# One transformer block with Sinkhorn attention on 8 cores: patches of image 0 before all weights, identity products in the fill, new order on all engines

**Trace summary.** How to read it: one execution, slowest core, us unless ns; L and a number is a source line. 1 busy time by engine, 2 the same in 40 slices (tenths; PEclk the granted TensorE clock), 3 DMA queues, 4 the chain that set the end, 5 groups by cost and what they waited for, 6 DMA issues and landing times.

```text
span 551.7 us, 13516 instructions; the slowest of 8 cores (543.8 to 551.7 us)
## 1 busy us (share of the span) xinstructions
PE 469.1 (85%) x4800; PEld 297.6 (54%) x4800; DVE 363.1 (66%) x1262; ACT 374.1 (68%) x1465; POOL 130.9 (24%) x208
## 2 busy tenths in 40 slices
PE   0168659989799989999999999899998899868895
PEld 0157424634465547565756676566555455543475
DVE  5035678678688666868985898489957854861150
ACT  1000559785769965979799889687999778854221
POOL 4026259783013400312040212101500200020020
PEclk9989655989899998999999999899999979978999
DMA  4515122021303120123022101210120000000100
GB/s 86 182 45 126 44 67 55 9 60 33 87 2 91 33 58 3 34 66 92 9 84 59 51 18 39 61 38 18 42 66 27 19 2 26 10 18 1 33 14 19
DMA packets 34141, 25.21 MB, mean 46 GB/s; under 512 B 6481, under 2 KB 32346, under 8 KB 34074
## 3 DMA queue, kind: packets, MB, share of 16 engines
q1 hardware_dynamic: 31786, 22.84, 15.1%
q10 hardware_dynamic: 2288, 1.50, 1.3%
HBM read 10.57 MB, written 2.81 MB: 24 GB/s over the span
## 4 chain that ended last, share of the span: by engine, by line
PE 50%; DVE 16%; ACT 12%; DMA 8%; SPq 5%; issue 4%; POOL 3%; DVEq 0%; POOLq 0%; ACTq 0%
PE bank L368 8%; PE bank L348 8%; PE bank L544 5%; PE bank L509 5%; PE bank L381 4%; PE bank L531 4%; ACT G L1611 4%; PE bank L464 4%; PE bank L486 3%; DMA a_spread<-a_rows_dram 3%; ACT PL L1611 2%; SPq L306 2%; ACT bank L1611 2%; DVE neg_r L1987 2%; DMA tok_w_sb<-in_tok_w 2%
## 5 line engine op out<-in xcount | busy, mean ns | idle before, releaser
L1611 ACT ACTIVATE bank<-bank,neg_r 128x274 f32<-128x274 f32 x216 | 100.5, 471 | 39.5 <-DVE neg_r L1987 38.8
L1611 ACT ACTIVATE G<-bank,neg_c 128x274 f32<-128x274 f32 x216 | 102.9, 497 | 20.3 <-DVE neg_c L1987 17.9
L1987 DVE TENSOR_REDUCE neg_c<-bank 128x1 f32<-128x274 f32 x216 | 83.7, 435 | 27.9 <-PE bank L348 25.9
L1987 DVE TENSOR_REDUCE neg_r<-bank 128x1 f32<-128x274 f32 x216 | 85.3, 433 | 20.9 <-PE bank L348 19.7
L1611 ACT ACTIVATE PL<-bank 128x274 f32<-128x274 f32 x216 | 82.9, 444 | 14.0 <-PE bank L348 13.1
L348 PE MATMUL bank<-k_stack,q_stack 96*128 96x274 bf16 (+1 forms) x384 | 82.7, 303 | 9.6 <-DMA k_stack<-log_rest 4.4
L544 PE MATMUL bank<-tok_w_sb,x_sb 128*128 128x192 f32 (+1 forms) x192 | 41.4, 376 | 28.2 <-DMA tok_w_sb<-in_tok_w 25.5
L1467 POOL TENSOR_TENSOR rstd_b<-mv_b,minus_half 128x3 f32<-128x3 f32 x8 | 7.3, 914 | 218.8 <-DVE mv_b L2138 218.8
L348 PEld LDWEIGHTS bank<-k_stack,q_stack 96*128 96x128 bf16 (+1 forms) x384 | 32.1, 101 | 44.3 <-issue 14.2
L1611 ACT ACTIVATION_READ_ACCUMULATOR PL<-bank 128x1 f32 x216 | 54.8, 254 | 0.0
L544 PEld LDWEIGHTS bank<-tok_w_sb,x_sb 128*128 128x128 f32 (+1 forms) x192 | 34.6, 196 | 32.4 <-DMA tok_w_sb<-in_tok_w 25.5
(11 more groups left out here) (184 smaller groups left out, 908.9 us busy)
## 6 DMA issues: line engine op xcount, KB each, us to landing
x_sb<-in_x SPq DMA_DIRECT2D x7, 588.0 KB, 5.2
q_stack<-qk_parts SPq DMA_DIRECT2D x48, 72.0 KB, 2.7
k_stack<-qk_parts SPq DMA_DIRECT2D x42, 72.0 KB, 3.2
a_spread<-a_rows_dram SPq DMA_DIRECT2D x32, 68.5 KB
q_stack<-qk_parts SPq DMA_DIRECT2D x48, 36.0 KB, 2.1
out_tokens<-out_sb SPq DMA_DIRECT2D x8, 192.0 KB
k_stack<-qk_parts SPq DMA_DIRECT2D x42, 36.0 KB, 2.1
a_rows_dram<-a_row SPq DMA_DIRECT2D x8, 137.0 KB, 2.3
```

The costliest lines, as they stand in the source:

```text
L1611: nc.scalar.activation(dst, bank[:, 0:S], ACT.Exp, accum_out=total[:, col:col + 1], **bias).then_inc(freed(job, image), 1)
L1987: nc.vector.tensor_reduce((neg_r, neg_c)[phase][:, col:col + 1], tile[:, 0:S], op=ALU.max, axis=AX_X, negate=True).then_inc(max_ready[phas ...
```

**Starting point.**

| what | value |
|---|---|
| median of 3 runs | 551.39 us (551.01 to 553.92) |
| profiled execution: its own time | 553.44 us |
| span of its slowest core (core 3) | 551.7 us |
| spans of all cores | 543.8 to 551.7 us |
| granted TensorE clock, mean of core 3 | 0.921 |
| busy: TensorE | 469.1 us (85%) |
| busy: ScalarE | 374.1 us (68%) |
| busy: VectorE | 363.1 us (66%) |
| busy: GpSimd | 130.9 us (24%) |
| chain that ended last | PE 50%, DVE 16%, ACT 12%, DMA 8%, SPq 5% |

**Reference program.**

```python
h = concat([cls, patchify(x) @ W + b, txt], axis=1)        # 64 x 274 x 192, 768 inputs a patch
n = layernorm(h)
q, k, v = heads(n @ Wq + bq), heads(n @ Wk + bk), heads(n @ Wv + bv)
scores = einsum('bhsd,bhtd->bhst', q, k) / sqrt(16)
ctx = einsum('bhst,bhtd->bhsd', _sinkhorn_plan(scores) * 274, v)
h = h + ln_g * layernorm(ctx @ Wo + bo + n) + ln_b
n = layernorm(h)
out = h + gelu(n @ (w_fc * scale_W0).T + b_fc * scale_b0) @ (w_proj * scale_W1).T + b_proj * scale_b1
```

**Patch.**

`spare(n, r)` is new: it issues n f32 products of the 128x128 identity with itself into columns 384 to 511 of a bank, which nothing reads. It is called with 74 products in nine places: 22 ahead of the first `embed`, 13 behind it, 38 at six places up to the first COLUMNS tiles of image 0, and 1 at the end of the FIRST tiles of image 1 (left out below). TensorE waits for GpSimd's identity before the first of them.

SyncE issues the patches of image 0 with the embedding weights first and the text of image 0 second. The output weights (`load_back_weights`) come third and the feed-forward weights (`load_ffn_weights`) come behind the patches of image 1. The patches of image 2 are issued behind the stacking of image 0's first two blocks.

On TensorE `project(0, ...)` comes directly behind `turn_hn(0, ...)`, and the embedding of images 1 and 2 comes later than before. VectorE splits the projection weights ahead of the first embedding's result, and takes q and k of image 0 ahead of the embedding of image 1. The order of the calls of all images is new on all engines, as are the banks; the calls themselves and their work are the same, and only the first part of each list is shown.

```diff
 
+            def spare(n, r):
+
+                if banks.uses[r] > 0:
+                    pe.wait_ge(bank_free[r], banks.uses[r])
+                for i in range(n):
+                    nc.tensor.matmul(psum[r][:, SPARE:SPARE + P], ident[:], ident[:], start=True, stop=True)
+
+            pe.wait_ge(pool_prep, POOL_FIRST)
+            spare(22, 0)
             embed(0, 0, 0)
             embed(0, 1, 1)
+            spare(13, 2)
             turn_hn(0, 0, 2)
             turn_hn(0, 1, 3)
-            embed(1, 0, 4)
-            project(0, 0, 5)
-            embed(1, 1, 6)
-            project(0, 1, 7)
-            values(0, 2, 0)
-            values(0, 0, 1)
-            project(0, 2, 2)
+            spare(3, 4)
+            project(0, 0, 4)
+            values(0, 0, 5)
+            project(0, 1, 6)
+            project(0, 2, 7)
+            embed(1, 0, 0)
+            embed(1, 1, 1)
+            values(0, 2, 2)
             values(0, 1, 3)
-            embed(2, 0, 4)
-            turn_hn(1, 0, 5)
-            embed(2, 1, 6)
-            scores(0, FIRST, 0, 7, 2, 1, 3, 5)
-            turn_hn(1, 1, 4)
-            scores(0, FIRST, 5, 6, 7, 2)
-            project(1, 0, 4)
-            scores(0, FIRST, 8, 1, 3, 5)
-            project(1, 1, 6)
-            scores(0, FIRST, 11, 7, 4)
+            spare(8, 4)
+            turn_hn(1, 0, 4)
+            spare(5, 6)
+            scores(0, FIRST, 0, 6, 0, 7)
+            turn_hn(1, 1, 1)
+            scores(0, FIRST, 3, 3, 4, 5, 2, 6)
+            project(1, 0, 0)
+            scores(0, FIRST, 8, 1)
+            project(1, 1, 7)
+            scores(0, FIRST, 9, 3, 4, 5, 2, 0)
+            embed(2, 0, 6)
+            scores(0, FIRST, 14, 1, 3, 4, 5, 2, 7)
+            embed(2, 1, 0)
+            scores(0, FIRST, 20, 1, 6, 3, 4, 5)
+            values(1, 2, 0)
             project(1, 2, 2)
-            scores(0, FIRST, 13, 1, 3, 5, 7, 4, 1, 6, 3, 0, 5, 7, 4, 1, 6)
-            values(1, 1, 3)
+            scores(0, FIRST, 25, 7, 1)
+            spare(13, 0)
             turn_logs("L", 0, 0, 0)
-            scores(1, FIRST, 0, 5, 7, 4)
-            scores(0, COLUMNS, 0, 1, 6, 0, 2)
-            values(1, 0, 5)
-            scores(0, COLUMNS, 4, 7, 4, 1, 6, 0, 2, 7)
+            spare(6, 6)
+            scores(1, FIRST, 0, 6, 3, 4)
+            spare(3, 5)
+            scores(0, COLUMNS, 0, 5, 7, 1, 0, 2, 6, 3, 4, 5)
...
@@ -1194,10 +1206,8 @@
                              txt[n, 0:P - CLS_ROW - 1, :]).then_inc(txt_in, 16)
                 sp.dma_start(h_sb[0:REST, 2, :],
                              txt[n, P - CLS_ROW - 1:NTXT, :]).then_inc(txt_in, 16)
-                if n == 0:
-                    load_weights()
-
-            def load_weights():
+
+            def load_back_weights():
 
                 sp.wait_ge(pool_prep, POOL_PREPS)
                 for rows, src in ((slice(0, P), slice(0, P)), (slice(0, P // 2), slice(P, E)),
@@ -1207,6 +1217,9 @@
                 for j in range(4):
                     sp.dma_start(bv_rest[32 * j:32 * j + 32, :, :],
                                  bv_by_place[j].partition_broadcast(32)).then_inc(back_in, 16)
+
+            def load_ffn_weights():
+
                 sp.dma_start(alpha_sb[:, 0:3], alpha_e.partition_broadcast(P)).then_inc(ffn_in, 16)
                 sp.dma_start(alpha_sb[:, 3:6], alpha_r.partition_broadcast(P)).then_inc(ffn_in, 16)
                 for dst, src in ((w0_raw, w_fc), (w1_sb[:], w_proj), (b0_sb[:], b_fc)):
...
                     stack_part(sp, n, b, *part)
 
+            load_x(0)
             load_txt(0)
-            load_x(0)
+            load_back_weights()
             load_x(1)
+            load_ffn_weights()
             load_txt(1)
-            load_x(2)
             stack_block(0, 0)
             stack_block(0, 1)
+            load_x(2)
             load_txt(2)
             stack_block(1, 0)
             stack_block(1, 1)
...
             split_hn(0, 0)
             split_hn(0, 1)
             stack_keys(1)
+            stack_keys(2)
             split_hn(1, 0)
-            stack_keys(2)
             exps(0, FIRST, 0, 1)
...
             constants()
+            split_front_weights()
             embed(0, 0)
-            split_front_weights()
             embed(0, 1)
             embed_statistics(0)
             normalise(0, h_sb, hn_sb, mv_f, rstd_f, "f", hn_ready)
             hn_low(0, 0)
             hn_low(0, 1)
+            take_qk(0, 0)
+            take_qk(0, 1)
             embed(1, 0)
-            take_qk(0, 0)
+            take_qk(0, 2)
             embed(1, 1)
-            take_qk(0, 1)
             embed_statistics(1)
-            take_qk(0, 2)
-            values(0, 0)
             normalise(1, h_sb, hn_sb, mv_f, rstd_f, "f", hn_ready)
             values(0, 1)
             hn_low(1, 0)
-            embed(2, 0)
-            embed(2, 1)
+            values(0, 0)
+            values(0, 2)
             maxes(0, FIRST, 0, 4)
-            embed_statistics(2)
             hn_low(1, 1)
             maxes(0, FIRST, 4, 8)
             take_qk(1, 0)
-            maxes(0, FIRST, 8, 15)
+            maxes(0, FIRST, 8, 14)
             take_qk(1, 1)
-            maxes(0, FIRST, 15, 17)
-            values(0, 2)
-            maxes(0, FIRST, 17, 27)
-            normalise(2, h_sb, hn_sb, mv_f, rstd_f, "f", hn_ready)
+            maxes(0, FIRST, 14, 17)
+            embed(2, 0)
+            maxes(0, FIRST, 17, 20)
+            embed(2, 1)
+            maxes(0, FIRST, 20, 23)
+            values(1, 2)
+            maxes(0, FIRST, 23, 27)
...
```

More of the change, by code:

```diff
@@ new lines, in _ @@
+            values(2, 1, 1)
+            scores(1, COLUMNS, 3, 3, 5)
+            t6(0, 4)
+            scores(1, COLUMNS, 5, 0, 6, 2)
+            turn_hn(3, 0, 1)
+            scores(1, COLUMNS, 8, 7, 3, 5)
+            context(0, 0, 4)
+            scores(1, COLUMNS, 11, 0, 1, 6, 2, 7)
+            context(0, 1, 3)
+            scores(1, COLUMNS, 16, 5, 0)
+            scores(2, FIRST, 5, 4)
+            scores(1, COLUMNS, 18, 1, 6, 3)
+            out_proj(0, 0, 2)
+            out_proj(0, 1, 7)
@@ new lines, in _ @@
+            scores(1, COLUMNS, 21, 5, 0)
+            out_proj(0, 2, 1)
+            scores(1, COLUMNS, 23, 2)
+            turn_hn(3, 1, 7)
+            scores(1, COLUMNS, 24, 6, 3, 5)
+            embed(4, 0, 1)
+            scores(2, FIRST, 6, 0, 2)
+            turn_logs("M", 1, 1, 6)
+            scores(2, FIRST, 8, 3)
+            embed(4, 1, 5)
+            scores(1, PLAN, 0, 1, 7, 6, 4)
+            project(3, 0, 0)
+            scores(1, PLAN, 4, 2, 3, 1, 7, 6, 4)
+            project(3, 1, 2)
@@ new lines, in _ @@
+            scores(1, PLAN, 10, 3, 1)
+            project(3, 2, 0)
+            scores(1, PLAN, 12, 7, 6, 4, 2)
+            values(3, 0, 3)
+            scores(2, FIRST, 9, 1)
+            scores(1, PLAN, 16, 7, 6, 4)
+            scores(2, FIRST, 10, 5)
+            turn_h2(0, 0, 2)
+            scores(1, PLAN, 19, 7, 0, 6, 3)
+            turn_h2(0, 1, 4)
+            scores(1, PLAN, 23, 7, 0, 6)
+            h4(1, 0, 1)
+            scores(1, PLAN, 26, 3)
+            scores(2, FIRST, 11, 7, 2)
@@ L788, in _ @@
-            scores(2, PLAN, 19, 2, 5, 6, 3)
+            scores(2, COLUMNS, 3, 5)
+            scores(3, FIRST, 3, 2)
+            scores(2, COLUMNS, 4, 4)
+            scores(3, FIRST, 4, 7)
+            scores(2, COLUMNS, 5, 3)
+            t6(1, 0)
+            scores(2, COLUMNS, 6, 6, 1)
+            ffn_down(0, 0, 5)
+            scores(2, COLUMNS, 8, 2)
+            scores(3, FIRST, 5, 4)
+            scores(2, COLUMNS, 9, 7, 3)
+            context(1, 0, 0)
+            scores(2, COLUMNS, 11, 6, 1, 5, 4, 2, 0)
@@ new lines, in _ @@
+            context(1, 1, 7)
+            scores(2, COLUMNS, 17, 3)
+            values(3, 2, 6)
+            turn_hn(4, 0, 1)
+            scores(2, COLUMNS, 18, 5, 4, 7)
+            out_proj(1, 0, 6)
+            scores(2, COLUMNS, 21, 2)
+            out_proj(1, 1, 0)
+            scores(2, COLUMNS, 22, 3, 5)
+            out_proj(1, 2, 6)
+            scores(2, COLUMNS, 24, 4, 0, 7)
+            embed(5, 0, 2)
+            embed(5, 1, 3)
+            turn_logs("M", 2, 1, 6)
+            turn_hn(4, 1, 5)
@@ new lines, in _ @@
+            scores(3, FIRST, 6, 4, 0)
+            ffn_down(0, 1, 7)
+            scores(2, PLAN, 0, 2, 1, 6, 4, 3)
+            project(4, 0, 5)
+            scores(2, PLAN, 5, 0, 2)
+            values(4, 0, 1)
+            scores(2, PLAN, 7, 6, 4, 3)
+            project(4, 1, 0)
+            scores(2, PLAN, 10, 5, 2)
+            project(4, 2, 7)
+            scores(2, PLAN, 12, 6, 4, 3, 5, 1, 2)
+            scores(3, FIRST, 8, 6)
+            ffn_down(0, 2, 4)
+            scores(2, PLAN, 18, 3, 0)
@@ L817, in _ @@
-            h6(2, 0, 6)
-            scores(3, COLUMNS, 0, 1, 5)
+            values(4, 1, 4)
+            turn_logs("L", 3, 0, 2)
+            scores(4, FIRST, 0, 6)
+            ffn_up(1, 2, 0)
```

(193 more changed lines are left out.)

1433 lines of the change are left out of this document (578 added, 855 removed).

**After the run.** Change in run time: -6.0%.

The changed kernel takes 519.06 us (median of 4 runs, 517.99 to 520.28) against 551.76 us (551.01 to 553.92): the ratio is 0.9402, interval 0.9368 to 0.9436, or 33 us less. The profiled execution took 520.28 us; its slowest core, core 5, has a span of 518.5 us, and the cores lie between 510.2 and 518.5 us.

The account below looks back on a forecast made before the run. The prediction took the late start of the fill and TensorE's half clock from 60 to 100 us as bounds: 551.4 - 15 (transfers) - 7 (clock) + 1 (identity products) = 530 us, range 518 to 542 us.

Parts of the forecast that it names:

- The fill, forecast 21 us shorter: Start of the kernel: earlier transfers 15 us and clock 7 us, less 1 us for identity products, taking 551.4 to 530 us.
- 15 us for the transfers: Fill: first score tile 19 us earlier through early patches, less 3 to 4 us for image 2's deferred embedding.
- less 1 us for the identity products: Fill: identity products fall mostly in waits, so only 1 us was counted against them.
- transfers and stacking: Fill: patches issued near 1 us start the embedding 13 us earlier; stacking, freed from image 2's patches, starts some 4 us earlier still.
- the faster embedding: First embedding: identity products run in the wait before it, so it takes about 4.5 instead of 6.8 us, 2 us less.
- First embedding 13 us earlier: Fill: image 0's patches, issued near 1 us, land at about 12 us, so the first embedding starts 13 us earlier.
- First score tile 19 us earlier: Fill: earlier embedding, faster embedding products and earlier stacking together bring the first score tile 19 us earlier.
- Clock 7 us: 60 to 100 us: 31.0 us of half-clock products would cost about 15.5 us at full clock; 7 us counted.
- Behind 100 us TensorE is the bound and its work is unchanged, so the new order gives 2 us either way: Stretch after 100 us: TensorE bounds it with unchanged work, so the new order changes the time by 2 us either way.
- VectorE as the next bound of the fill: 60 to 100 us: VectorE, busy 31.5 of 40 us, bounds the stage next, so the clock counts only 7 us.
- The price of the other side: Eight images: an engine waits some 3 us at each and the fill's clock stays at half, ending at 556 us; slower 0.05.

**Why the prediction was right, and the step that failed.**

The prediction was 530 us with a range of 518 to 542 us; the kernel took 519.06 us against 551.76 us. The direction holds, and the range does by 1 us; the gain of 33 us is half as large again as the 21 us forecast. Below, the fill is the time up to the turning of image 0's column logs, and half-clock time is that at a granted clock of 0.50. The kernels below ran on different chips, so a ratio is that to the kernel before on the same chip.

**The main cause** is a sum of three parts, some 13, 13 and 7 us, each shown by a kernel with and one without it. Moving the patches of image 0 ahead of the weights, alone, took the kernel before from a ratio of 1 to 0.9768, and undoing it in the changed kernel cost 14.3 us (533.35 us). The new order of the calls took the kernel with early patches from 538.55 to 525.5 us, on the same chip, or from 0.9768 to 0.9539. The identity products took the new order from 525.5 us to the measured 519.06 us, or from 0.9539 to 0.9402.

**The fill, forecast 21 us shorter: the sum holds, in part by luck, as its terms missed in both directions.** The sum was 15 us for the transfers and 7 us for the clock, less 1 us for the identity products. The fill ends at 76.4 instead of 97.2 us (medians of the cores), 20.8 us earlier. Early patches alone gave 12.7 us of this, the new order 3.9 us (16.6 us together, where 13 us were forecast for transfers and stacking) and the identity products 4.2 us (where 8 us were forecast, with the faster embedding). Inside it, on the slowest cores (by the medians of the cores the first embedding, the turning of tokens and the first score tile come 14.7, 14.4 and 14.4 us earlier):

- First embedding 13 us earlier: it starts 16.9 us earlier, since the first half of its weights is in by 8.7 us. It takes 4.3 us of products, as said (4.5); behind late weights, where the clock had fallen again, it took 6.68 us with the same identity products ahead of it. The lead is not kept in full: the text of image 0 lands at 17.5 us and holds the layer norm, so the turning of tokens is 15.4 us earlier (21.2 against 36.6 us).
- First score tile 19 us earlier: it comes 15.7 us earlier (39.0 against 54.7 us). SyncE's stacking starts 17.1 us earlier, but ScalarE's queue stacks the last key blocks from 34.2 to 38.2 us.
- Clock 7 us: without the identity products the new order took 525.5 us, so they give 6.4 us, or 7.6 us by the ratios. But only 4.2 us are in the fill, where the 7 us were counted, and 2.8 us come behind it. They hold the half-clock time of the fill at 20 instead of 41 us.

**"Behind 100 us TensorE is the bound and its work is unchanged, so the new order gives 2 us either way": this step failed.** The stretch behind the turning of image 0's column logs takes 436.3 instead of 449.4 us, 13.1 us less, which is all of the miss: 2.2 us came with the early patches, 8.1 us with the new order and 2.8 us with the identity products. The calls are the same, but their time is not fixed: the products there take 401.4 instead of 414.2 us, while TensorE's idle time is about the same (34.4 against 36.2 us). The clock differs, at half speed for 20.6 instead of 42.3 us, and so do the waits over 2 us: two with 7.7 us in all instead of four with 11.1 us (medians of the cores). One place in the kernel before, core 3, by the timeline of TensorE and the windows around it:

```profile
146.71 0.69 PE L348 MATMUL bank<-q_stack,k_stack 99*128 99x274 bf16 x3 [2.92 <-DVE ctxT L2127]
```

```profile
139.00:147.00 8.00, 4.98 (x66) 2.38 (x58) 3.99 (x12) 4.82 (x22) 0.00 (x0) 1.00 0.41 102
147.00:153.00 6.00, 5.59 (x26) 3.33 (x24) 4.62 (x15) 5.28 (x22) 0.00 (x0) 0.50 0.01 3
```

TensorE waits 2.92 us for VectorE's context, which waits for a transfer, and then works 6 us at 0.50. In the changed kernel the tile behind the same context waits 0.26 us, and one more behind it 0.52 us:

```profile
119.25 0.29 PE L348 MATMUL bank<-k_stack,q_stack 96*128 96x274 bf16 x1 [0.26 <-DVE ctxT L2141]
```

The same with the last column logs: before, two waits of 2.66 and 3.26 us and then 0.50 until 491.5 us; after, two of 0.37 and 1.12 us and a clock of 0.99. Timeline of TensorE before (core 3), then after (core 5), then the windows of both:

```profile
483.95 0.22 PE L473 MATMUL bank<-ident_bf,log_parts 128*9 128x128 bf16 x1 [2.66 <-DVE log_parts L2027]
487.66 2.01 PE L348 MATMUL bank<-k_stack,q_stack 102*128 102x274 bf16 x8 [3.26 <-DMA k_stack<-log_rest]
```

```profile
448.38 0.22 PE L473 MATMUL bank<-ident_bf,log_parts 128*9 128x128 bf16 x1 [0.37 <-DVE log_parts L2041]
452.08 1.11 PE L348 MATMUL bank<-k_stack,q_stack 102*128 102x274 bf16 x8 [1.12 <-DMA k_stack<-log_rest]
```

```profile
485.00:491.50 6.50, 3.84 (x18) 2.54 (x19) 5.15 (x27) 3.34 (x18) 1.81 (x2) 0.50 0.02 6
```

```profile
446.00:460.00 14.00, 11.32 (x120) 6.90 (x118) 8.92 (x44) 8.41 (x46) 3.24 (x4) 0.99 0.06 19
```

The Trainium skill describes this under "TensorE: Matmul & The Clock Gate", section "HAM oscillation — how this bites in real kernels": a wait for a transfer lets the clock fall back, and the next products start slow. The trace agrees, with a wait for VectorE in place of one for a transfer: 1.00 up to the end of the wait of 2.92 us, 0.50 behind it.

How much of it is the clock was tested in the old order: 38 identity products in four waits of the stretch, these among them, halved the half-clock time (40.7 to 20.3 us), cut the other products by 7.1 us and the stretch by 5.7 us (447.3 to 441.6 us). The time of the whole kernel moved by 2.3 us only (534.78 to 532.44 us), inside its interval, and the median core of an execution by 5.3 us (529.3 to 524.0 us). So the new order's gain behind the fill is shown to be its order's (447 to 450 us in the kernels with the old order and no identity products there, 436 to 439 us in all three with the new one), the clock's part of it is supported by that stretch at some 6 us, and the remaining 5 us to the 436.3 us of the changed kernel are another effect of the order. They are not half-clock time: at 20.3 us of it the old order's products took 406.9 us, at 20.6 us of it the new order's took 401.4 us. Single cores say the same: with 31 to 35 us of half-clock time the stretch took 442.8 to 444.7 us on four cores with the old order and 437.5 to 441.5 us on six with the new one. Why the same products take less time in the new order at the same half-clock time stays open; no run changed the order of the steady part by pieces.

**VectorE as the next bound of the fill** was the reason for counting 7 of 15.5 us for the clock. That a part only arrives is borne out: in the old order with early patches the fill's half-clock time fell from 47.8 to 23.8 us with 88 identity products, its other products took 11.0 us less, and the fill became only 2.7 us shorter. But the bound is another. In the chain of waits of that kernel from 45 to 82 us ScalarE has 13.2 us, SyncE's issue of DMAs 9.9 us, VectorE 4.3 us and TensorE 3.5 us, and the longest piece is ScalarE's exponentials:

```profile
66.06 12.99 ACT G L1630 x54
```

In the kernel before, too, ScalarE has 16.5 us of the chain from 60 to 100 us, TensorE 10.1 us and VectorE 6.3 us.

**The price of the other side** does not add up: some 3 us at each of eight images and 7 us of clock missing would make 561 us of the 530 us, not 556 us. Neither came: TensorE's idle time behind the fill is 1.8 us shorter, and the fill's half-clock time fell by half.

**What to carry to other kernels.**

A stretch in which TensorE is 92% busy (414.3 of 452.3 us) can still have time to give: compare its granted clock with 1, and look for the waits after which it falls. Here a new order with fewer long waits made such a stretch 8.1 us shorter, part of it by the clock. Filling waits with idle products pays only where they end with the wait: 74 gave 6.4 us here, and in the old order 128, more than the waits hold, came out 1.2% slower than 88. Such products must write a bank that is free before the wait, not the one that the next call waits for.

**What the runs showed of the hardware.**

- An f32 product of the 128x128 identity has two records in the trace and takes 0.235 us at the full clock (13 in 3.06 us).
- In the fill of the old order with early patches, 24.0 us less at half clock cut the other products by 11.0 us, near half of it, but brought the end of the fill only 2.7 us forward.
